# Three blocks of a graph layer made one, with key rows from TensorE and one table of row sums

**Trace summary.** The page is one execution under the profiler, slowest core; times in us unless marked ns, Lnnn a source line. Parts: engine busy times, 40 slices in busy tenths (PEclk is TensorE's granted clock), DMA queues, the critical chain, the costliest instruction groups (busy, mean ns, idle before and its releaser), DMA issues. The chain is left out here.

```text
span 2767.5 us, 39491 instructions
## 1 busy us (share of the span) xinstructions
PE 2482.8 (90%) x10702; PEld 1552.9 (56%) x10702; DVE 1863.2 (67%) x4311; ACT 1382.5 (50%) x3812; POOL 1081.0 (39%) x868
## 2 busy tenths in 40 slices
PE   3995899999879999999971999999999989959869
PEld 2562466844346666666641666666666646634453
DVE  5571741451468898899867899999999943324582
ACT  1110210110348888888861889889899831001310
POOL 3877300000046666666620566666666610000000
PEclk9987987989889999999985999999999999879888
DMA  7220121003045555555530555444444420020001
GB/s 253 76 63 1 39 60 69 4 30 90 12 125 160 161 160 160 161 161 160 160 86 21 133 110 112 98 98 95 94 97 97 95 66 1 0 74 0 1 0 37
DMA packets 272617, 236.72 MB, mean 86 GB/s; under 512 B 170439, under 2 KB 214298, under 8 KB 272463
## 3 DMA queue, kind: packets, MB, share of 16 engines
q0 software_dynamic: 157760, 135.99, 19.2%
q1 hardware_dynamic: 112719, 93.43, 13.8%
q10 hardware_dynamic: 2063, 6.40, 0.7%
HBM read 214.47 MB, written 62.17 MB: 100 GB/s over the span
## 5 line engine op out<-in xcount | busy, mean ns | idle before, releaser
L1530 PE MATMUL pey<-W2Ev,erT 128*125 128x512 f16 x2040 | 468.4, 379 | 0.0
L1530 PE MATMUL pey<-W2Ek,erT 128*125 128x512 f16 x2040 | 468.3, 379 | 0.0
L1316 POOL DMA_INDIRECT hg<-hidden_k,srci x170 | 221.7, 1304 | 535.3 <-POOLq L1128 481.4
L1530 PEld LDWEIGHTS pey<-W2Ek,erT 128*125 128x125 f16 x2040 | 272.7, 136 | 136.4 <-issue 0.2
L1530 PEld LDWEIGHTS pey<-W2Ev,erT 128*125 128x125 f16 x2040 | 272.2, 136 | 136.2 <-DVE erT L1356 0.2
L1316 POOL DMA_INDIRECT hg<-hidden_v,srci x170 | 208.8, 1228 | 319.7 <-DVE ehs L1345 224.0
L1345 DVE TENSOR_TENSOR ehs<-peh,hg 125x512 f32<-125x512 f32 x340 | 235.2, 692 | 99.9 <-PE peh L1512 86.9
L1459 ACT ACTIVATE esq<-ehs 125x512 f32<-125x512 f32 x340 | 214.2, 630 | 133.8 <-DVE ehs L1345 133.7
L1323 POOL DMA_INDIRECT eqg<-queries,dsti x170 | 206.0, 1212 | 148.3 <-DVE logits L1388 147.1
L1329 POOL DMA_INDIRECT aggregate<-etot,scati x170 | 231.6, 1362 | 69.1 <-issue 49.8
L1470 ACT ACTIVATE er<-pet,edge_bev,edge_gv 128x125 f32<-128x125 f32 x680 | 251.6, 449 | 0.2 <-issue 0.2
(11 more groups left out here) (362 smaller groups left out, 4231.2 us busy)
## 6 DMA issues: line engine op xcount, KB each, us to landing
ef<-in_edge_attr SPq DMA_DIRECT2D x340, 64.0 KB, 3.9
shared<-edge_keys SPq DMA_DIRECT2D x17, 625.0 KB, 4.2
edr<-in_dst SPq DMA_DIRECT2D x170, 61.0 KB
counts<-shared ACTq DMA_DIRECT2D x1, 3750.0 KB, 23.9
aggregate<-shared SPq DMA_DIRECT2D x1, 2937.0 KB, 14.0
shared<-counts SPq DMA_DIRECT2D x10, 273.4 KB
counts<-cnum,cidx POOLq DMA_INDIRECT x170, 2.6
hg<-hidden_k,srci POOLq DMA_INDIRECT x170, 5.7
```

What stands on the lines that cost most here:

```text
L1316: g.indirect_dma_start(out=hg[:, u, :], out_offset=None, in_=tab[mode][:, :], in_offset=bass.IndirectOffsetOnAxis(ap=env.srci[:, c:c + 1], ...
L1530: last = pe.matmul(py[u % 2][0:P, :], rT[:, u, r, sl(k)], W2[:, w2, k, :], start=(k == 0 and r == w2), stop=(k == KC - 1 and r == 1))
```

**Starting point.**

| What | Value |
|---|---|
| time, median of three runs (range) | 2765.81 us (2765.17 to 2766.78) |
| profiled execution: its own time, its span | 2769.18 us, 2767.5 us |
| TensorE busy, whole span | 2482.8 us (90%) |
| VectorE, ScalarE, GpSimd busy, whole span | 1863.2, 1382.5, 1081.0 us |
| granted TensorE clock, mean | 0.925 |

**Computes.**

```python
xn = _layernorm(x, axis=-1)
x = x + _L0_gnn_ref(xn, edge_index_t, W, b, a) + _L0_mix_ref(xn[None], w_qkv, w_out, b_out)[0]

def _L0_gnn_ref(features, edges, W, b, a):
    emb = features @ W + b
    s_node = emb @ a[:512, 0]
    t_node = emb @ a[512:, 0]
    src, dst = edges[:, 0], edges[:, 1]
    e = jnp.exp(jax.nn.leaky_relu(s_node[src] + t_node[dst], negative_slope=0.1))
    row_sum = jax.ops.segment_sum(e, src, num_segments=N)
    results = jax.ops.segment_sum(e[:, None] * emb[dst], src, num_segments=N)
    return results / row_sum[:, None]

def _L0_mix_ref(x, w_qkv, w_out, b_out):          # linear attention, 8 heads of 64
    q, k, v = jnp.split(x @ w_qkv, 3, axis=-1)    # each split into heads
    q = jax.nn.elu(q) + 1.0
    k = jax.nn.elu(k) + 1.0
    kv = jnp.einsum('bhnd,bhnm->bhdm', k, v)
    z = 1.0 / (jnp.einsum('bhnd,bhd->bhn', q, k.sum(axis=2)) + 1e-06)
    return (jnp.einsum('bhnd,bhdm->bhnm', q, kv) * z[..., None]) @ w_out + b_out
```

**Change tried.** The prologue, the first mixer and the graph attention become methods that one block calls in turn, and their buffers are carved from one tensor and from the weights that are no longer needed. The key rows no longer pass through DRAM: TensorE makes them in PSUM, two products of a one-hot column with the fp16 index rows for each pair of chunks (source plus 1250 times destination), and VectorE compares from there. The transposes of the normalised tiles stand between the mixer's first products. The order of the transfers is index rows, clearing of the table, inputs, weights. The mixer's weights come in two loads with semaphores of their own, the part for k and v first, so that the first products need that part alone. The row sums of AT are added up over tiles by GpSimd first, so that ten products with ones are left.

```diff
--- before.py
+++ after.py
...
+PAIRS = [2] * 37 + [1] * 11
+AHEAD = 12
...
-        if g >= KR:
-            sp.wait_ge(self.compared, GR * (g - KR + 1))
-        sp.dma_start(self.key_rows[:, g % KR, :], bcast(self.keys[g * GR * P:(g + 1) * GR * P], 128, GR * P))\
-          .then_inc(self.loaded[g % KR], 16)
...
+    def place(self, group):
+        return sum(PAIRS[0:group]), self.banks[group % 2 if group < AHEAD else 0]
+    def rows(self, pe, n):
+        for group in range(self.paired, min(len(PAIRS), self.paired + n)):
+            first, bank = self.place(group)
+            earlier = self.place(group - 1)[0] if 1 <= group < AHEAD else first
+            if earlier:
+                pe.wait_ge(self.compared, 2 * earlier)
+            for p in range(first, first + PAIRS[group]):
+                to = bank[0:P, 2 * P * (p - first):2 * P * (p - first + 1)]
+                for i in range(2):
+                    last = pe.matmul(to, self.pick16[:, i, p:p + 1].to_broadcast([CR, P]),
+                                     self.row16[:, i, :, :].rearrange("p h e -> p (h e)"), start=(i == 0), stop=(i == 1))
+            last.then_inc(self.rows_ready, 1)
+            self.paired = group + 1
...
-                sp.wait_ge(s_rowf, 4)
-                sp.dma_start(counts.keys.rearrange("(p h e) -> p h e", h=2, e=P), keyr[:, :, :]).then_inc(s_key, 16)
-                sp.wait_ge(s_key, 16)
-                for g in range(2):
-                    counts.load(sp, g)
...
+    def act(self, act):
+        env, s, x = self.env, self.s, self.x
+        act.wait_ge(s["row"], 80)
+        act.wait_ge(s["zero"], 1)
+        act.dma_start(self.counts.cnt.rearrange("(p k a) o -> p k (a o)", p=128, k=ZC),
+                      env.zero[:, :].bitcast(F16).unsqueeze(1).to_broadcast([128, ZC, 2 * N])).then_inc(s["clear"], 16)
+        for p0, p1 in SPLIT:
+            act.dma_start(env.X[p0:p1, :, :], x.rearrange("(t p) d -> p t d", p=P)[p0:p1, :, :]).then_inc(s["x"], 16)
+        self.ln.act(act)
...
+        dve.tensor_copy(counts.row16[:, :, :, :], self.rowi[:, 0:2, :, :]).then_inc(s["rowf"], 1)
...
+        dve.scalar_tensor_tensor(counts.cidx[:, :], self.own[:, :], float(N), counts.keyf[:, :], ALU.mult, ALU.add).then_inc(s["col"], 1)
+        dve.wait_ge(s["col"], 11)
+        counts.count(dve, AHEAD // 2)
...
+        self.counts.rows(pe, AHEAD)
...
+            if t >= 2:
+                self.count(dve, 2)
...
+            self.count(dve, 1)
...
+        if norm:
+            norm.flip(pe, 0)
+            norm.flip(pe, 1)
+        pe.wait_ge(s["mix_kv_weights"], 16 * (call + 1))
+        for t in range(T):
+            if norm:
+                pe.wait_ge(norm.s["xnT"], norm.b + t + 1)
+            if t >= 2:
+                pe.wait_ge(s["mix_kf"], b + t - 1)
+                pe.wait_ge(s["mix_v"], b + t - 1)
+            product(ring[t % 2][0:P, :], t, W, D).then_inc(s["mix_k_done"], 1)
+            if norm and t < 2:
+                for tile in ((2, 3, 4), (7, 8))[t]:
+                    norm.flip(pe, tile)
+            if t >= 2:
+                self.rows(pe, 1)
+            product(ring[2 + t % 2][0:P, :], t, W, 2 * D).then_inc(s["mix_v_done"], 1)
+            if norm and t < 2:
+                for tile in ((5, 6), (9,))[t]:
+                    norm.flip(pe, tile)
+            if t >= 2:
+                self.rows(pe, 1)
+            if t:
+                kv(t - 1)
+        kv(T - 1)
...
+            last.then_inc(s["mix_q_ps"], 1)
+            self.rows(pe, 1)
...
-                        if g == KR + 2:
-                            ahead.start(sp)
...
-                    counts.scatter(g, GR, CUT)
...
+    def pool(self, pool):
+        g, AT, colsum = self.g, self.AT, self.colsum
+        for j in range(1, T):
+            pool.wait_ge(g["at"], j + 1)
+            if j > 1:
+                pool.wait_ge(g["colsum"], j - 1)
+            pool.tensor_tensor(colsum, AT[:, 0, :] if j == 1 else colsum, AT[:, j, :], ALU.add).then_inc(g["colsum"], 1)
...
+        pe.wait_ge(g["colsum"], T - 1)
+        for t in range(T):
+            last = pe.matmul(rsum[0:P, 2 * t:2 * t + 2], colsum[:, sl(t)], env.ones[0:P, 0:2], start=True, stop=True)
+        last.then_inc(g["rs_ps"], 1)
+        flipped = 0
+        for t in range(YB, T):
+            pe.wait_ge(g["x"], t - YB + 1)
+            for j in range(T):
+                last = pe.matmul(ysum[t % YB][0:P, :], AT[:, j, sl(t)], emb[:, j, :], start=(j == 0), stop=(j == T - 1))
+            last.then_inc(g["ps"], 1)
+            while flipped < min(2 * (t - YB) + 1, t):
+                ln.flip(pe, flipped)
+                flipped += 1
+        for t in range(flipped, T):
+            ln.flip(pe, t)
...
+def first_layer(env, src, dst, x, mix_w, gat_w, shared, cnt, agg, ffn_w):
     with ExitStack() as ctx:
+        low = env.sb(ctx, "low", [128, 12944])
+        banks = env.banks(ctx, "one", 8)
+        ring, kvp, ln_bank, key_bank = banks[0:4], banks[4:6], banks[6], banks[7]
         sb = lambda n, s, d=F32: env.sb(ctx, n, s, d)
...
+        env.zero = shared[:, 0:N]
+        env.allone = sb("allone", [P, P])
+        env.srcf = sb("srcf", [P, CH])
+        counts = Counts(env, sb("keyf", [P, CH]), shared[0:P, 2 * N:2 * N + 2 * P].rearrange("p (s e) -> p s e", s=2),
+                        sb("cidx", [P, CH], I32), sb("cnum", [P, CH]), sb("cnum16", [P, CH], F16),
+                        sb("row16", [CR, 2, 2, P], F16), sb("pick16", [CR, 2, CR], F16), [key_bank, ln_bank], cnt)
+        start = Prologue(env, low, ctx, counts, ring, ln_bank, src, dst, x)
+        at = [0]
+        mix = LinearAttention(env, 0, mix_w, True, lambda shape: carve(low, at, shape), ring, kvp, counts)
+        emb = mix_w.qkv[0:P, :, :].rearrange("p k m -> p (k m)")[:, 0:T * D].rearrange("p (t d) -> p t d", t=T)
+        junk = mix_w.out[0:P, 0:2, :]
+        gat = GraphAttention(env, gat_w, counts, shared, low, emb, junk, ctx, kvp, ln_bank, ring + [key_bank])
+        with env.nc.Block() as block:
             @block.sync
             def _(sp):
...
+                start.sp(sp)
+                sp.wait_ge(start.s["x"], 32)
+                mix_w.start(sp)
+                gat_w.start(sp)
+                clear_aggregate(env, sp, agg)
+                gat.sp(sp)
+                sp.wait_ge(gat.g["rs_ps"], 1)
+                ffn_w.start(sp)
+            @block.scalar
+            def _(act):
+                start.act(act)
+                mix.act(act)
+                gat.act(act)
             @block.gpsimd
             def _(pool):
...
+                start.pool(pool)
+                start.pool_rest(pool)
+                gat.pool_nodes(pool, (start.s["sel"], 7))
+                pool.wait_ge(start.s["clear"], 16)
+                counts.scatter(pool)
+                gat.pool(pool)
             @block.vector
             def _(dve):
...
+                start.dve(dve)
+                start.dve_norm(dve)
+                dve.wait_ge(start.s["sel"], 7)
+                mix.dve_k(dve)
+                mix.dve_q(dve)
+                gat.dve_picks(dve)
+                mix.dve_out(dve)
+                gat.dve(dve)
             @block.tensor
             def _(pe):
...
+                start.pe(pe)
+                pe.wait_ge(start.s["col"], 5)
+                pe.wait_ge(start.s["sel"], 7)
+                mix.pe(pe, start.ln)
+                gat.pe(pe)
...
-                for t in range(T):
-                    if t >= 2:
-                        pe.wait_ge(g["x"], t - 1)
-                    if t >= YB:
-                        pe.wait_ge(g["x"], t - YB + 1)
-                        for j in range(T):
-                            pe.matmul(ysum[t % YB][0:P, :], AT[:, j, sl(t)], emb[:, j, :], start=(j == 0), stop=(j == T - 1))
-                    for j in range(T):
-                        last = pe.matmul(rsum[t % 2][0:P, 0:2], AT[:, j, sl(t)], env.ones[0:P, 0:2], start=(j == 0), stop=(j == T - 1))
-                    last.then_inc(g["ps"], 1)
-                    if t >= 2:
-                        ln.flip(pe, t - 2)
-                ln.flip(pe, T - 2)
-                ln.flip(pe, T - 1)
```

More of the change, by code:

```diff
@@ L105, in start, with carve @@
         with self.env.nc.allow_non_contiguous_dma("some are 512 values as columns"):
-            for to, array in self.loads[first:last]:
-                sp.dma_start(to, array).then_inc(self.ready, 16)
+            for to, array, ready in self.loads[first:last]:
+                sp.dma_start(to, array).then_inc(ready, 16)
+def carve(tensor, at, shape, dt=F32):
+    parts, sizes = shape[0], shape[1:]
+    n = 1
+    for v in sizes:
+        n *= v
+    words = n if dt != F16 else (n + 1) // 2
+    a = tensor[0:parts, at[0]:at[0] + words]
+    at[0] += words
+    if dt != F32:
+        a = a.bitcast(dt)[:, 0:n]
+    names = "abcd"[:len(sizes)]
+    if len(sizes) > 1:
+        a = a.rearrange("p (" + " ".join(names) + ") -> p " + " ".join(names), **dict(zip(names, sizes)))
```

(227 more changed lines are left out.)

741 lines of the change are left out of this document (427 added, 314 removed).

**After the run.** Faster: a run takes 1.6% less time than it did.

The changed kernel takes 2723.44 us (median of four runs, 2722.15 to 2724.45), the kernel before 2766.3 us beside it (four runs): a ratio of 0.9843, 95% interval 0.983 to 0.9856, or 42.9 us less. The profiled execution has a span of 2722.8 us, against 2767.5 us; these two single executions lie 44.7 us apart, a little more than the medians.

The account below looks back on a forecast made before the run. The prediction took TensorE and the scattered writes of counts to bound the kernel in turn where the change acts. Embeddings 6 us earlier plus 19 us from row sums made 25 us less, 2741 us, range 2720 to 2758 us.

Parts of the forecast that it names:

- The row sums: Behind the front: 200 instructions for row sums, 28.7 us, become 20 of 3 us; less 7 us in waits, 19 us gained.
- give back some 7 us in waits: In the row-sum gain: waits at the first update of x and its transposes lose some 7 us of it again.
- The mixer's start: At the mixer's first products, which need only a part of the weights: start near 45 us instead of 55.5 us.
- TensorE's new work in the mixer: In the mixer: transposes on one bank about 10 us, key rows 23 us, turn-taking with VectorE about 3 us.
- The embeddings: Behind the mixer: the embeddings may start at once, about 6 us earlier than at 272.7 us.
- the mixer end at 267 us: At the mixer's end: near 267 us with the new work, so the 32 us of idle time are mostly refilled.
- The writes of counts: On the count table: first write near 24 us, last landing near 298 us at the old pace, before the embeddings end.
- The way to a slower kernel: On the writes: VectorE's denser work holds all 170 at 1.71 us plus 0.3 us, about 2795 us; chance of slower 0.05.

**Why the prediction was right, and which terms were off.**

The forecast was 2741 us in a range of 2720 to 2758 us, and the kernel takes 2723.4 us. The direction and the main mechanisms were right; both gains were put too low, so the errors did not cancel, and the measured time lies 3.4 us inside the lower end of the range. What made the kernel faster is, first and mainly, the removal of 180 thin instructions for row sums: put into the kernel before alone, with the transposes in the new order, that edit took it from 2767.0 us to 2737.2 us, 29.8 of the 42.9 us. The rest comes from the front (all that lies ahead of the row sums), where the last write of counts and the start of the embeddings both came earlier.

**The row sums, forecast 19 us, measured 31.7 us in the traces.** The forecast took the right instructions away (28.7 us of products of AT with two columns of ones became 2.2 us, where it said 3 us), and then failed in the term "give back some 7 us in waits": nothing was given back. TensorE was idle for 5.5 us of this stretch before and for 5.4 us after; it waits 1.1 us for the first updated tile of x. What the forecast also did not see is the clock. In the kernel before the granted clock of this stretch was 0.81 of 2.4 GHz, in the changed one 0.95. TensorE had been busy without a gap since 323.6 us when it fell, near 379.6 us: the lines of the kernel before (TensorE's timeline) show it among the products with ones.

```profile
375.76 9.07 PE L784 MATMUL gp<-ones,AT 125*125 125x2 f32 x60
384.70 1.07 PE L381 MATMUL gln<-ident,XN 125*128 125x125 f32 x4
385.56 4.20 PE L784 MATMUL gp<-ones,AT 125*125 125x2 f32 x20
...
395.43 11.05 PE L782 MATMUL gy<-emb,AT 125*125 125x512 f32 x20
...
408.88 8.75 PE L782 MATMUL gy<-emb,AT 125*125 125x512 f32 x20
417.47 2.24 PE L784 MATMUL gp<-ones,AT 125*125 125x2 f32 x20
...
420.03 10.45 PE L782 MATMUL gy<-emb,AT 125*125 125x512 f32 x20
```

The first sixty instructions with ones take 0.151 us each on average, the next twenty 0.210 us, and a transposed tile 1.07 us where it takes 0.59 us in the changed kernel: TensorE had gone from the 2.4 GHz level (granted clock 1.00 until 379 us) to the 1.2 GHz level (0.50 from 380 to 400 us). The output products and transposes that stayed took 57.9 us in all before and 51.0 us after. The 26.5 us of products that are gone and these 6.9 us are 33.4 us by groups, whose times overlap a little; TensorE's busy time fell by 31.6 us. That the thin products lowered the clock is argued from this order and from the run of the kernel before with the new row sums alone, where the stretch shows 0.97 and lasts 56 us; no run varied their width. The transfer of the experts' weights, which runs beside the first fall (DMA share 1.36 from 376 to 382 us), is not enough for it: with the new row sums alone the same transfer (1.36 from 386 to 390 us) left the clock at 1.00, and in the kernel before the clock fell twice more, at 420.5 and 444.5 us, behind twenty instructions with ones and with next to no DMA. Behind two other such groups it did not fall. The Trainium skill, TensorE: Matmul & The Clock Gate, section LDWEIGHTS (loading the stationary operand), gives the time of a weight load as its columns divided by 1.2, in ns, so an estimate of 104 ns for 125 columns. The trace's pace comes near it: ten row sums as 20 instructions in 2.24 us are 112 ns each at the higher clock level. The records of the weight loads themselves read longer, 189 ns at the median, since they overlap; so that a product with two columns costs what its weights cost is argued from the pace, not shown.

**The mixer's start, forecast 45 us, measured 40.5 us, from 55.5 us.** The first products did wait for a part of the weights alone, 3.5 us. But the weights were not what made the start late before. TensorE's first transposes came at 36.6 us, not much later than in the changed kernel (34.2 us); the mixer then had to wait for all ten, which VectorE paced until 54.6 us, and for the block's end (TensorE's timeline before):

```profile
52.65 1.93 PE L381 MATMUL ln_ps<-ident,XN 125*128 125x125 f32 x8 [0.56 <-DVE XN L356]
```

In the changed kernel two transposes stand ahead of the first product and eight behind it. The new order of the transfers alone left the mixer's start at 57.1 us.

**TensorE's new work in the mixer, forecast 36 us, measured 31.9 us.** The mixer lasts 217.1 us instead of 185.2 us: 11.3 us more in the first two tiles, between whose products the transposes of the normalised tiles stand, 16.9 us where key rows are made between the products for k, v and q, and 3.7 us at the denominators of the attention, nearly all of it waits for VectorE. Most of the 15.0 us that the earlier start gained is thus paid again in the first two tiles. Making the key-row products twice took the kernel from 2723.4 us to 2734.5 us: 10.1 us more ahead of the counts became 11.1 us more in all, so this work lies on the path.

**The embeddings, forecast 6 us sooner, measured 15.2 us sooner.** The two differences above add up to it: 4.5 us from the start and 4.1 us from the work, 8.6 of the 9.2 us. The forecast had the mixer end at 267 us, so that 26 of the old pause of 32 us would be refilled; it ended at 257.7 us, and 17 us were.

**The writes of counts, forecast to start at 24 us and land by 298 us, hidden.** They start at 19.0 us and land near 277 us, 21 us before they are asked for. The start was set by the clearing of the table, which took 13.0 us instead of 23.9 us; the index rows were in use at 5.7 us instead of 17.1 us. The old pace that the forecast used held the idle time at block ends (5.9 us at the prologue's) and twenty writes beside the embeddings, of which many took 1.64 us instead of 1.19 us; now only the last few do. The way to a slower kernel, all writes at 1.71 us each, did not come about: their mean is 1.205 us, with 0.3 us between two.

**What the forecast did not say is that the parts of the front are tied together.** With the mixer's block made to end 30 us sooner, alone, the kernel before took 2762.5 us, since TensorE then waited 28.7 us for the counts instead. With the transfers reordered, alone, it took 2765.8 us: the keys' store and load through DRAM and a block's end, 12.5 us, held the writes back. With the new row sums, the new order and the writes merely shared out anew among the old three blocks, it took 2724.6 us, no different from the change. So one block and key rows from TensorE were a way to the front's gain, but not needed: they removed the DRAM trip and the waits at block ends, and together with the moved transposes they cost TensorE 32 us in the mixer.

**What to carry to other kernels.**

A product with two columns cost TensorE 0.11 to 0.21 us an instruction here, so where another engine is idle, sums of a large operand along the contraction are worth making there first, and on TensorE once. Where a stage waits for two things that end at about the same time, here a block's end and a chain of writes, an edit that removes one of them measures as little (4.5 us of a pause of 32 us); look for the second in the trace before judging the first. And work that is moved into a pause is free only as long as the pause lasts: in the changed kernel the pause is gone, and of 12.7 us more of key-row products 11.1 us were paid.

**What the runs showed of the hardware that was not expected.**

TensorE's granted clock fell from 1.00 to 0.50 while the engine worked without a gap, on products of two columns: 0.112 us an instruction at the 2.4 GHz level (in the changed kernel's ten row sums), 0.210 us at the 1.2 GHz level (in the kernel before, from 385.6 us). That these products are the cause was argued above, not shown.

An addition of 125x1250 values on GpSimd took 3.54 to 4.00 us for the first six tiles and 2.40 to 2.83 us for the last three (timeline of GpSimd in the changed kernel); it stayed hidden behind the 5.4 us that TensorE takes for a tile. The traces tie the longer time to VectorE: beside each of the first six it runs its leaky-relu step, an instruction of 1.46 us over a whole tile, beside the last three it does not. In the kernel before with the new row sums alone, seven of the nine additions lie beside that step; those seven take 3.54 to 3.99 us, the other two 2.40 and 2.82 us. No run moved the step away.

```profile
340.10 3.99 POOL L721 TENSOR_TENSOR shared<-shared,low 125x1250 f32<-125x1250 f32 x1 [1.76 <-DVE low L767]
345.49 2.40 POOL L721 TENSOR_TENSOR shared<-shared,low 125x1250 f32<-125x1250 f32 x1 [1.40 <-DVE low L767]
```

The Trainium skill, GPSIMD Engine Reference, section 3.1 Elementwise — side-by-side cycle accounting, gives 4497 ns for such an addition of 2048 values a partition; taken in proportion, an estimate of 2.74 us for 1250, which the last three tiles bear out and the first six exceed.
